# Moving the loads of the next head's decay rows and keys ahead of the projection weights in the sync engine's order

## What was changed

In the sync engine's body of a head, `inputs` comes first, then `wo`, then `inverse.load`; the wait for the z projections and the reload of `wf` come after them, ahead of `inverse.store` and `blocks`. The waits that guard each load go with it. A semaphore increment that nobody waited for is dropped.

```diff
-        weights_used = sem("weights_used")
...
             def body(m, e, prev, nxt):
                 h = 2 * m + e
                 m1, e1, h1 = after(m, e)
-                if nxt and not (m is LAST and e == 0):
-                    sp.wait_ge(z_proj, 2 * PV * (h + 1))
-                    sp.sem_inc(weights_used, 1)
-                    sp.wait_ge(v_conv, PV * G * (h + 1))
-                    front_weights(e, h + 2)
-                if not is_first(h, 2):
-                    sp.wait_ge(y_ready, B * (h - 1))
-                sp.dma_start(wo[e][:].rearrange("p v c -> p (v c)"), k.wo_d[bass.ds(h, 1)].rearrange("o p f -> (o p) f")).then_inc(wo_loaded[e], 16)
                 if nxt and not is_first(h):
                     sp.wait_ge(g_ready, B * h)
                     sp.wait_ge(e_ready, B * h)
                 if nxt:
                     inputs(e1, h1)
+                if not is_first(h, 2):
+                    sp.wait_ge(y_ready, B * (h - 1))
+                sp.dma_start(wo[e][:].rearrange("p v c -> p (v c)"), k.wo_d[bass.ds(h, 1)].rearrange("o p f -> (o p) f")).then_inc(wo_loaded[e], 16)
                 if nxt and e == 0 and m is not LAST:
                     inverse.load(sp, m + 1, m)
+                if nxt and not (m is LAST and e == 0):
+                    sp.wait_ge(z_proj, 2 * PV * (h + 1))
+                    sp.wait_ge(v_conv, PV * G * (h + 1))
+                    front_weights(e, h + 2)
                 if nxt and e == 1:
                     for x in range(2):
                         sp.wait_ge(zm_loaded[x], 16 * (2 * GB - 1) * (m + 1))
```

## The program it belongs to

```python
x = x + _L0_attn_ref(_layernorm(x, axis=-1), ...)   # the block of this change
...
def step(S, inp):                                   # one token, all heads
    q_t, k_t, v_t, b_t, d_t = inp
    Sk = jnp.einsum('bhi,bhipj->bhpj', k_t, S)
    dv = b_t[..., None] * (v_t - Sk)
    upd = jnp.einsum('bhi,bhpj->bhipj', k_t, dv)
    S = S * d_t[:, :, None, :, None] + upd
    o = jnp.einsum('bhi,bhipj->bhpj', q_t, S)
    return (S, o)
...
out = out * rms * norm_w
out = out.reshape(Bq, Tq, VD) * jax.nn.silu(z)
y = jnp.einsum('btd,cd->btc', out, W_out)
```

## The kernel as it stood

| | |
|---|---|
| median of 3 runs | 1814.8 us (1809.94 to 1816.78) |
| the profiled execution's own time | 1811.46 us |
| its span in the profile | 1809.8 us |
| busy: TensorE (PE) | 1491.4 us, 82% of the span |
| busy: VectorE (DVE) | 1025.8 us, 57% |
| busy: ScalarE (ACT) | 650.4 us, 36% |
| busy: GpSimd (POOL) | 492.8 us, 27% |
| mean granted TensorE clock | 0.887 of full speed |
| DMA | 91.70 MB, mean 51 GB/s |

### One profiled run, no edit

One profiled execution on the slowest core, in us unless ns is written; L12 is line 12 of the kernel. 1 busy time (PEld: TensorE's weight loads), 2 busy tenths in 40 slices (PEclk: granted clock), 3 DMA queues, 4 the chain that ended last, 5 costly groups with the idle time before them and its releaser, 6 DMA issues. The chain is left out here.

```text
span 1809.8 us, 25654 instructions
## 1 busy us (share of the span) xinstructions
PE 1491.4 (82%) x9896; PEld 1037.1 (57%) x9896; DVE 1025.8 (57%) x1806; ACT 650.4 (36%) x1268; POOL 492.8 (27%) x777
## 2 busy tenths in 40 slices
PE   4896789889888988988898899848999468566777
PEld 3453567657666765765676677645566357244443
DVE  3696456446645744654664567352233652877895
ACT  1352544434434444434444354211111131434540
POOL 0082370540731812704605510000000110001320
PEclk9898899889889988988998899978999766678899
DMA  1443320330232033023203210043000000000000
GB/s 32 134 138 118 79 84 7 79 90 29 51 90 77 3 90 78 21 70 79 79 11 79 90 53 7 1 187 125 0 0 1 10 10 1 0 1 0 1 0 24
DMA packets 107460, 91.70 MB, mean 51 GB/s; under 512 B 86032, under 2 KB 92688, under 8 KB 104272
## 3 DMA queue, kind: packets, MB, share of 16 engines
q1 hardware_dynamic: 107344, 90.11, 17.1%
HBM read 69.62 MB, written 20.47 MB: 50 GB/s over the span
## 5 line engine op out<-in xcount | busy, mean ns | idle before, releaser
L1624 PE MATMUL ps<-xT,wf 128*128 128x512 f32 x640 | 332.8, 646 | 15.4 <-PEq L1254 8.3
L1150 DVE SCALAR_TENSOR_TENSOR hd_vT<-ps,wf,hd_vT 128x510 f32<-128x510 f32 (+2 forms) x192 | 143.0, 746 | 92.4 <-ACT hd_vT L1883 87.9
L1624 PEld LDWEIGHTS ps<-xT,wf 128*128 128x128 f32 x640 | 118.6, 204 | 121.3 <-issue 108.1
L1150 DVE SCALAR_TENSOR_TENSOR hd_kq<-ps,wf,hd_kq 128x510 f32<-128x510 f32 (+2 forms) x96 | 71.5, 746 | 148.6 <-ACT hd_kq L1877 146.3
L2018 DVE SCALAR_TENSOR_TENSOR hd_bp<-ps,w,hd_E 128x512 f32<-128x512 f32 (+1 forms) x256 | 138.7, 611 | 24.4 <-issue 24.4
L1755 PE MATMUL ps<-hd_Z,hd_square 64*64 64x64 f32 x512 | 55.2, 300 | 96.2 <-ACT hd_square L1938 96.2
L1709 PE MATMUL ps<-hd_wo,hd_gT 128*128 128x256 f32 x512 | 124.6, 387 | 7.1 <-DVE x L2070 6.9
L2070 DVE SCALAR_TENSOR_TENSOR x<-ps,hd_inv,x 128x256 f32<-128x256 f32 x256 | 105.7, 475 | 35.8 <-PE ps L1709 27.9
L1248 POOL TENSOR_TENSOR h_inv_inv<-h_inv_inv,h_inv_prod 128x31 f32<-128x31 f32 (+15 forms) x217 | 117.1, 540 | 17.0
L276 PE MATMUL ps<-xT,gate 128*128 128x512 f32 x256 | 115.2, 604 | 5.7 <-PEq L161 5.7
L1755 PEld LDWEIGHTS ps<-hd_Z,hd_square 64*64 64x64 f32 x512 | 52.7, 211 | 102.2 <-issue 102.2
(11 more groups left out here) (280 smaller groups left out, 3061.2 us busy)
## 6 DMA issues: line engine op xcount, KB each, us to landing
hd_cbc<-crow_d SPq DMA_DIRECT2D x16, 1024.0 KB, 7.5
wf<-in_wf SPq DMA_DIRECT2D x16, 646.0 KB, 4.3
kT_d<-ks_kc SPq DMA_DIRECT2D x16, 512.0 KB, 3.1
hd_kq<-kT_d SPq DMA_DIRECT2D x16, 512.0 KB, 9.5
hd_Z<-invT_d SPq DMA_DIRECT2D x64, 64.0 KB, 4.4
hd_wo<-in_wo SPq DMA_DIRECT2D x16, 256.0 KB, 4.5
gate<-in_gate SPq DMA_DIRECT2D x1, 4096.0 KB, 15.3
h_inv_gram<-gram_d SPq DMA_DIRECT2D x28, 128.0 KB, 8.3
```

The source lines that it names most:

```text
L1150: done(n, nc.vector.scalar_tensor_tensor(out=acc[:, :, back:T], in0=raw[:, :, 0:T - back], scalar=taps[:, TAPS - 1 - back:TAPS - back], in ...
L1624: last = nc.tensor.matmul(k.ps[:, g, :], wf[e][:, at:at + P], k.xT[:, c, g * BANK:(g + 1) * BANK], start=c == 0, stop=c == KT - 1)
```

## Forecast, written ahead of the run

TensorE was taken to set the pace in the heads, idle at the second level of the block solve. 1814.8 - 96 (idle) - 14 (faster matmuls) + 5 (new waits) is about 1710 us, range 1680 to 1742.

## Measured

Run time went down by 8.0%.

The kernel after takes 1670.02 us (median of four runs; 1668.29 to 1673.04) against 1815.79 us before (with a fourth run beside the three of the table): a ratio of 0.9197, 95% interval 0.9175 to 0.922, or 145.8 us less. The profiled span is 1667.8 us.

What follows compares the result with a forecast made beforehand.

Steps and rivals of the forecast that it cites:

- The main cause: Heads: TensorE's level-two solve waits for ScalarE's copy, late through GpSimd's mask, which needs decay rows and keys; 96.2 us.
- The idle time: TensorE ahead of the level-two block solve: 96.2 us of waiting in 14 heads goes nearly whole.
- The 5 us set aside for new waits: Whole kernel: small new waits may give back 5 us of the gain.
- The clock: TensorE's matmuls in the heads: without the pause, faster by an estimated 1 us a head, 14 us.
- VectorE's wait for the grams: Even heads: VectorE waits 84.9 us in 7 heads, overlapping the pause, so not added to the gain.
- The feared way to no gain: In-order sync engine reaches early loads late; the 14 pauses only change releaser, time near 1815 us; within 0.5%: chance 0.04.

Runs made afterwards that it cites:

- the shorter filler: Kernel before with seven needless 128x512 matmuls, in place of thirteen, on TensorE in the pause of heads 1 to 14; 1787.01 us, ratio 0.9832.

## Review

### Why the prediction had the cause right and its size wrong

The forecast was 1710 us, with a range of 1680 to 1742; the kernel took 1670.02 us, 10 us under the range.

**The main cause was the one named, but it was worth 145.8 us and not 105 us.** Before, the sync engine issued the next head's decay rows and keys only once TensorE was through the z projections; GpSimd's mask came late, ScalarE waited for the mask before it made the copy that TensorE needs for the second level of its block solve, and TensorE stood still for about 6.9 us in each of 14 heads. After, it does not. In the heads, which are 145.2 us shorter, that is 95.7 us of idle time and 49.5 us of matmuls that run faster because no pause stands ahead of them. With the decay rows and keys alone moved, the kernel took 1704.3 us, 111.5 of the 145.8 us. With all loads left early and ScalarE held by needless copies for 6.9 us a head (the mask had held it for 7.6 us), the time went back to 1804.6 us: 134.6 us came back for 86.2 us of pause.

**The idle time: right.** The prediction took TensorE's whole wait of 96.2 us as gain, on the ground that the engine had little other idle time in the heads. It fell to 1.7 us, and the idle time elsewhere in the heads stayed (22.3 us before, 21.1 after). The 5 us set aside for new waits were not needed.

**The clock: the step that failed.** The prediction read a granted clock of 0.83 in one window of 20 us around the pause as 6.8 us at the lower level, and of these counted 1 us a head, 14 us in all, as matmuls that would run faster without the pause. No row stood behind that 1 us. Measured: 49.5 us, or 3.5 us a head. The slow stretch lay behind the pause, on work, and hardly on the pause: the granted clock was 0.89 over the 6.8 us of pause and 0.50, TensorE's lower level of 1.2 GHz, over the next 8.5 us, in which the engine was busy all the time. The same matmuls, from the start of the solve on, took 11.40 us there and 7.33 us in the kernel after: 4.07 us were lost, nearly half of the 8.5 us. The Trainium skill, "TensorE: Matmul & The Clock Gate", section "HAM oscillation — how this bites in real kernels", describes a kernel whose matmuls start at the lower clock after every wait for a load, and reckons the loss as half of the throttled time. The trace here comes near that half where TensorE is busy throughout, with 4.07 of 8.5 us.

The window misled as well, for it ended at 721 us, in the middle of the slow stretch, which went on to about 724 us. Yet half of its 6.8 us would have been 3.4 us a head, 48 us, close to the 49.5 us measured. That would have been in part luck: by the two windows, about 1.5 us of the 6.8 us lay on the pause, where they cost nothing, and 3.3 us of slow work lay beyond its end.

**That the clock follows these pauses, and not the loads, is shown from both sides.** The rival was that the burst of loads in the pause (DMA share 1.03) slowed the matmuls behind it. With the pause put back and the loads early, TensorE's busy time in the heads was 907.9 us, as before (907.4). With the loads late and the pause filled by needless matmuls, the clock in the heads was 0.99, and the real work took 856.8 us, as after (857.9). With a filler of 6.2 us, about the pause's length, the kernel was 28 us faster than before, at 1787.0 us, though it did 86.4 us of needless work.

**VectorE's wait for the grams: right not to add it, but it was next in line.** The prediction left out 84.9 us of VectorE waiting for the grams, as it overlapped with the pause. With the grams alone loaded early the kernel took 1809.4 us, 0.26% less than before. With the decay rows and keys alone early it took 1704.3 us: the pause was gone, and on even heads TensorE then waited 24.3 us in all for a chain that began at the grams. Early grams are worth 6.5 us by themselves and, with the output weights that moved along with them, 34 us once the rows and keys are early; that is 34 of the 145.8 us. What the output weights have of this was not tried by itself; the profiles show no wait of the heads that ends on them.

**The feared way to no gain did not come.** The prediction feared that the sync engine would reach the early loads late, behind the store of the block inverses and the wait for the previous outputs. In the even head shown, the store was issued at 564.06 us and the decay rows and keys 9 us behind it, still 41 us ahead of the reload of the projection weights `wf`. The wait for the previous outputs does stand ahead of the grams now, but they are issued 22 us ahead of `wf`.

The two profiled spans differ by 142.0 us, 3.2 us less than the heads: the stretch ahead of the heads took 157.0 us before and 154.0 us after, and the layers behind them, which nobody changed, 626.9 us before and 633.1 us after (624.0 to 633.3 us in the profiles of the other runs). Why these vary is open.

### What to carry to other kernels

A pause of a TensorE that is otherwise busy can cost its own length and then a slow stretch behind it: here 6.9 us cost 10.4 us a head. To price one, take the granted clock of the work behind the pause, in a window that begins where the pause ends and reaches until the matmuls are back to their shorter duration; a window around the pause mixes idle time, where a low clock is free, with work, where it is not.

Where one engine issues all loads in order, put those with the oldest conditions first: a wait for something recent holds up every load behind it. And when a long wait goes, look at what it covered: here 84.9 us of another engine's wait was free until then, and left in place, together with late output weights, it would have given back 34 us.

### What the runs showed of the hardware that was not expected

How little of the low clock lies on the pause itself: 0.89 over the pause, 0.50 over the 8.5 us behind it. The length of a pause alone does not tell whether a slow stretch follows. With the shorter filler, 2.22 us left of a pause were followed by a solve of 3.65 us at a granted clock of 0.50, and 0.62 and 1.13 us by one of 2.05 us. With only the decay rows and keys moved, seven waits of TensorE were left ahead of line 1764, a later step of the same solve; behind those of 3.31 and 3.44 us the granted clock was 1.00, and behind the other five, of 2.59 to 3.89 us, the matmuls ran slower:

```profile
430.13 2.02 PE L1764 MATMUL ps<-hd_R,hd_Z 128*128 128x128 f32 x16 [3.31 <-ACT hd_Z L1919]
...
652.12 2.02 PE L1764 MATMUL ps<-hd_R,hd_Z 128*128 128x128 f32 x16 [3.44 <-ACT hd_Z L1919]
```

What decides it is open. And an engine that does useless work can be quicker than one that waits: the kernel with 86.4 us of needless matmuls beat the one that paused in their place by 28 us.

The loads also landed sooner where they were not issued right behind the projection weights (medians from issue to landing). The decay rows took 5.1 us in the three kernels that issue them early and 7.2 to 7.6 us in the four that don't, the keys 5.8 to 5.9 us against 9.0 to 9.5 us. The grams took 3.3 us in the kernel after and 8.3 us before.
